# Slots of a decoder layer's step are reassigned, and three of eight expert masks are computed on VectorE

**Profiler page.** One profiled execution on the slowest core, in us unless ns is written; L12 is line 12 of the kernel. 1 busy time (PEld: TensorE's weight loads), 2 busy tenths in 40 slices (PEclk: granted clock), 3 DMA queues, 4 the chain that ended last, 5 costly groups with the idle time before them and its releaser, 6 DMA issues.

```text
span 774.0 us, 15223 instructions
## 1 busy us (share of the span) xinstructions
PE 688.1 (89%) x5442; PEld 485.6 (63%) x5442; DVE 541.5 (70%) x1201; ACT 402.8 (52%) x748; POOL 602.2 (78%) x712
## 2 busy tenths in 40 slices
PE   4464899999999999999999999999999999999882
PEld 1142576767676676767676766767576766767561
DVE  4438578585868687685968686786958686877562
ACT  2250544556565645565565646555564656464442
POOL 8236678888888898988888888988888888953452
PEclk9985699999999999999999999999999999999895
DMA  5883343425353423434343433433253534030000
GB/s 144 234 237 100 86 171 101 155 82 180 104 174 117 166 89 99 158 98 164 96 174 116 174 96 112 144 118 151 90 177 99 174 116 146 30 116 17 0 15 14
DMA packets 57707, 93.50 MB, mean 121 GB/s; under 512 B 5400, under 2 KB 45208, under 8 KB 55576
## 3 DMA queue, kind: packets, MB, share of 16 engines
q1 hardware_dynamic: 57632, 92.53, 36.8%
HBM read 74.95 MB, written 17.04 MB: 119 GB/s over the span
## 4 chain that ended last, share of the span: by engine, by line
PE 65%; DVE 15%; POOL 7%; issue 7%; ACT 3%; DMA 2%; SPq 0%; DVEq 0%; POOLq 0%; ACTq 0%
PE ps_hid L823 8%; PE ps_at L896 7%; PE ps_moe L834 7%; PE ps_hid L825 6%; PE ps_hid L824 6%; PE ps_moe L837 5%; PE ps_moe L835 5%; PE ps_score L879 4%; DVE smax L689 3%; POOL hid_l L445 3%; DVE hid_l L727 2%; PE ps_pf L948 2%; PE ps_at L984 2%; DVE ln_st L713 2%; PE ps_pf L970 2%
## 5 line engine op out<-in xcount | busy, mean ns | idle before, releaser
L564 ACT ACTIVATE hid_h<-hid 128x512 fp32r<-128x512 f32 x256 | 160.0, 632 | 224.1 <-DVE hid L747 223.7
L747 DVE SCALAR_TENSOR_TENSOR hid<-ps_hid,gates 128x512 f32<-128x512 f32 x256 | 176.0, 688 | 101.5 <-POOL hid_l L445 68.4
L445 POOL TENSOR_TENSOR hid_l<-hid,hid_h 128x512 fp32r<-128x512 f32 x128 | 164.6, 1286 | 51.7 <-ACT hid_h L564 32.6
L727 DVE TENSOR_TENSOR hid_l<-hid,hid_h 128x512 fp32r<-128x512 f32 x128 | 98.9, 772 | 32.8 <-ACT hid_h L564 27.4
L417 POOL TENSOR_SCALAR picked<-ge 128x256 f32<-128x256 int32 x128 | 114.9, 898 | 7.0 <-DMA ge<-in_gate_e 1.6
L834 PE MATMUL ps_moe<-hid_h,wout_h 128*128 128x512 f32 x256 | 117.6, 459 | 0.0
L823 PE MATMUL ps_hid<-x1h,win_h 128*128 128x512 f32 x256 | 111.5, 435 | 5.2 <-DVE hid L747 2.4
L419 POOL TENSOR_TENSOR picked<-picked,gw 128x256 f32<-128x256 f32 x128 | 104.1, 813 | 10.7
L837 PE MATMUL ps_moe<-hid_l,wout_h 128*128 128x512 f32 x256 | 103.3, 404 | 2.8 <-POOL hid_l L445 2.2
L825 PE MATMUL ps_hid<-x1l,win_h 128*128 128x512 f32 x256 | 102.2, 399 | 0.0
L824 PE MATMUL ps_hid<-x1h,win_l 128*128 128x512 f32 x256 | 101.8, 398 | 0.0
(11 more groups left out here) (94 smaller groups left out, 985.4 us busy)
## 6 DMA issues: line engine op xcount, KB each, us to landing
gates<-gate_dram SPq DMA_DIRECT2D x16, 2048.0 KB, 7.2
k_stack<-k_dram SPq DMA_DIRECT2D x16, 384.0 KB, 3.7
k_heads<-k_dram SPq DMA_DIRECT2D x64, 96.0 KB
q_stack<-q_dram SPq DMA_DIRECT2D x16, 384.0 KB, 3.7
q_heads<-q_dram SPq DMA_DIRECT2D x64, 96.0 KB
xt<-in_x_t SPq DMA_DIRECT2D x16, 256.0 KB, 3.3
k_dram<-k_parts SPq DMA_DIRECT2D x16, 256.0 KB, 2.0
q_dram<-q_parts SPq DMA_DIRECT2D x16, 256.0 KB, 2.0
```

The lines of the kernel that those rows point to most:

```text
L445: nc.gpsimd.tensor_tensor(hid_l[:, c % HB, :], hid[:, c % HB, :], hid_h[:, c % HP, :].bitcast(F32), ALU.subtract).then_inc(low_odd, 1)
L564: nc.scalar.activation(hid_h[:, c % HP, :], hid[:, c % HB, :], ACT.Copy).then_inc(high_done, 1)
L727: nc.vector.tensor_tensor(hid_l[:, c % HB, :], hid[:, c % HB, :], hid_h[:, c % HP, :].bitcast(F32), ALU.subtract).then_inc(low_even, 1)
L747: nc.vector.scalar_tensor_tensor(out=hid[:, c % HB, :], in0=ps_hid[c % 2][:], scalar=0.0, in1=gates[:, s.eu, c // 2, :], op0=ALU.max, op1= ...
```

**Old kernel.**

| | before |
|---|---|
| median of three runs | 773.53 us (772.37 to 776.37) |
| the profiled execution's own time | 775.82 us |
| its span in the trace | 774.0 us |
| TensorE busy | 688.1 us, 89% |
| VectorE busy | 541.5 us, 70% |
| ScalarE busy | 402.8 us, 52% |
| GpSimd busy | 602.2 us, 78% |
| mean granted TensorE clock | 0.961 of full speed |
| 135 to 650 us: TensorE, VectorE, GpSimd busy | 496.47, 387.39, 451.84 of 515 us |
| 0 to 135 us: TensorE busy | 90.59 us |
| 45 to 90 us: granted TensorE clock | 0.58 |

**Reference program.**

```python
H, hd, E = 16, 8, 8
def attn(x):                                    # x: (128, 64, 128)
    q, k, v = (proj(W, b) for W, b in ((Wq, bq), (Wk, bk), (Wv, bv)))
    scores = einsum('bqhd,bkhd->bhqk', q, k) / sqrt(hd) + alibi_bias
    return einsum('bld,ed->ble', softmax(scores) @ v, Wo) + bo
def experts(x, weights, ensembles):             # weights, ensembles: (128, 64 k, 64 tokens)
    h = relu(einsum('edi,bsi->bsed', proj_in, x))          # 8 experts x 256
    o = einsum('eid,bsed->bsei', proj_out, h)
    gate = einsum('bks,bkse->bse', weights, one_hot(ensembles, E))
    return einsum('bsei,bse->bsi', o, gate)
def ffn(x):
    idx = argmax(log_softmax(logits) - log(-log(u)))
    return x @ W[idx] + b[idx]
x = layernorm(x + attn(x))
x = layernorm(x + experts(x, ctx, itok))
x = layernorm(x + ffn(x))
```

**Patch.** Tables of slots are replaced: the logits lie in slots 2 to 5 (before 2, 4, 6, 8), with their exponentials in the same slots but the last one, in 6; the values' product in slot 1 (3); the products of probabilities and values in 3, 4 and twice in 6 (3, 6, 7, 9); the normalisations in 4 and 6 (6, 10); scores in 6 to 12 (9 to 15), their maxima in 6 to 14; keys in 8 (9), queries in 10 and 11 (11 and 12); the turning of the attention's output and its projection in 8 and 9 (11, 12), the sum behind it in 9; x1 is scaled in 11, turned in 13 and its low part taken in 15 (14, 15, 15). The gate rows are turned in slot 2 and kept in slot 4 (both 1). Three of the eight masks, each a comparison and a product on GpSimd, become one fused instruction each on VectorE in slot 3. Step -1 no longer has a table of its own for the logits.

```diff
-ROWS_SLOT = 1
-PICK_SLOTS = {1: (0, 1), 2: (2,), 4: (3, 4), 6: (5, 6), 8: (7,)}
-TREE_SLOTS = {8: (0,), 11: (1,), 12: (2, 3), 14: (4,)}
-GATE_SLOT = 14
-SCORE_SLOTS = {9: (0,), 10: (1,), 11: (2,), 13: (3, 4), 14: (5,), 15: (6, 7)}
-MAX_SLOTS = {10: (0,), 11: (1,), 12: (2,), 13: (3,), 14: (4, 5, 6), 15: (7,)}
-LOGIT_SLOTS = {2: (0, 1), 4: (2, 3), 6: (4, 5), 8: (6, 7)}
-FIRST_LOGIT_SLOTS = {2: (0, 1), 3: (2, 3), 5: (4, 5), 7: (6, 7)}
-WEIGH_SLOTS = {3: 0, 6: 1, 7: 2, 9: 3}
-NORM_SLOTS = {6: 0, 10: 1}
+ROWS_SLOT = 2
+PICK_AT = (0, 1, 2, 4, 6)
+PICKV_AT = (3, 3, 3)
+PICKP, PICKV = 5, 3
+TREE_AT = (8, 10, 13, 13, 13)
+GATE_SLOT = 15
+SCORE_AT = (6, 6, 7, 8, 10, 10, 11, 12)
+MAX_AT = (6, 6, 8, 9, 10, 10, 12, 14)
+LOGIT_AT = (2, 2, 3, 3, 4, 4, 5, 5)
+EXP_AT = (2, 2, 3, 3, 4, 4, 5, 6)
+WEIGH_AT = (3, 4, 6, 6)
+NORM_AT = (4, 6)
...
-K_SLOT, Q_SLOT, V_SLOT = 9, 11, 3
-KL_SLOT, QL_SLOT = 9, 12
-X2_SLOT, X2T_SLOT, FFN_SLOT, SUM_SLOT, STAT_SLOT, Y_SLOT = 3, 5, 7, 7, 8, 12
-RSTD1_SLOT, X2B_SLOT, RSTD2_SLOT, RSTD0_SLOT = 3, 4, 11, 12
-VAR1_SLOT, X1_SLOT = 2, 14
-EO_FIRST = (3, 5, 10, 13)
-HIGH_LAST = (4, 10, 13)
+K_SLOT, Q_SLOT, V_SLOT = 8, 10, 1
+KL_SLOT, QL_SLOT = 9, 11
+X2_SLOT, X2T_SLOT, FFN_SLOT, SUM_SLOT, STAT_SLOT, Y_SLOT = 4, 5, 7, 7, 8, 15
+RSTD1_SLOT, X2B_SLOT, RSTD2_SLOT, RSTD0_SLOT = 2, 7, 9, 10
+VAR1_SLOT, X1_SLOT = 2, 11
+EO_FIRST = (3, 5, 11, 13)
+HIGH_LAST = (1, 9)
 LOW_LAST = (5,)
-POOL_FIRST = (1, 3, 11, 13)
-OT_SLOT, WO_SLOT = 11, 12
+POOL_FIRST = (1, 11, 13)
+OT_SLOT, WO_SLOT = 8, 9
+X1T_SLOT, X1L_SLOT = 13, 15
+SUM0_SLOT, VAR0_SLOT, VAR2_SLOT = 9, 10, 9
+KEEP_SLOT = 4
+XB_SLOT = 0
...
@@ GpSimd
-                pool.wait_ge(eq_done, E * s.pb + e + 1)
+                pool.wait_ge(eq_done, PICKP * s.pb + e + 1)
...
                 if n == 0:
-                    pool.wait_ge(picked_done, E * (s.pb + 1))
+                    pool.wait_ge(picked_done, PICKP * (s.pb + 1))
+                    pool.wait_ge(pickedv_done, PICKV * (s.pb + 1))
...
@@ VectorE
+            def pick_expert(s, e):
+
+                if e == PICKP:
+                    if due(s.pb):
+                        dve.wait_ge(gate_done, s.pb)
+                    dve.wait_ge(ld_gate[s.pu], 32 * s.ph + 32)
+                nc.vector.scalar_tensor_tensor(out=picked[:, e, :, :], in0=ge[:, s.pu, :, :], scalar=float(e),
+                                               in1=gw[:, s.pu, :, :], op0=ALU.is_equal, op1=ALU.mult).then_inc(pickedv_done, 1)
...
@@ TensorE
                     if s.attend:
-                        for j in (FIRST_LOGIT_SLOTS if s.fixed == -1 else LOGIT_SLOTS).get(c, ()):
+                        for j in due_at(LOGIT_AT, c):
                             logit(s, j)
```

More of the change, by code:

```diff
@@ L74, with due_at @@
 SETUP_END = 30
-K_SLOT, Q_SLOT, V_SLOT = 9, 11, 3
-KL_SLOT, QL_SLOT = 9, 12
-X2_SLOT, X2T_SLOT, FFN_SLOT, SUM_SLOT, STAT_SLOT, Y_SLOT = 3, 5, 7, 7, 8, 12
-RSTD1_SLOT, X2B_SLOT, RSTD2_SLOT, RSTD0_SLOT = 3, 4, 11, 12
-VAR1_SLOT, X1_SLOT = 2, 14
-EO_FIRST = (3, 5, 10, 13)
-HIGH_LAST = (4, 10, 13)
-LOW_LAST = (5,)
-POOL_FIRST = (1, 3, 11, 13)
-OT_SLOT, WO_SLOT = 11, 12
+K_SLOT, Q_SLOT, V_SLOT = 8, 10, 1
[5 more added lines that the diff above has]
+HIGH_LAST = (1, 9)
+LOW_LAST = (5,)
+POOL_FIRST = (1, 11, 13)
[4 more added lines that the diff above has]
+XB_SLOT = 0
+MH_SLOT, ML_SLOT = 0, 2
+def due_at(table, c):
+    return [n for n, slot in enumerate(table) if slot == c]
 class Step:
@@ L243, in decoder_layer @@
         picked_done = sem("picked_done")
+        pickedv_done = sem("pickedv_done")
         tree_done = sem("tree_done")
@@ L368, in step @@
                     sp.dma_start(xt[:, s.au, :], x_t[s.t + 3]).then_inc(ld_xt[s.au], 16)
-                    sp.wait_ge(picked_done, E * s.pb)
+                    sp.wait_ge(picked_done, PICKP * s.pb)
+                    sp.wait_ge(pickedv_done, PICKV * s.pb)
                     sp.dma_start(gw[:, s.au, :, :], gate_w[s.t + 3]).then_inc(ld_gate[s.au], 16)
@@ L456, in step @@
                     pool.wait_ge(ld_xtok[s.au], 16 * s.ah + 16)
-                    nc.gpsimd.tensor_tensor(xtok[:, s.au, :, :], xtok[:, s.au, :, :],
-                                            attn_bias.unsqueeze(1).broadcast_to([P, NT, D]), ALU.add).then_inc(xb_done, 1)
                 for c in range(SLOTS):
+                    if s.attend and c == XB_SLOT:
+                        nc.gpsimd.tensor_tensor(xtok[:, s.au, :, :], xtok[:, s.au, :, :],
+                                                attn_bias.unsqueeze(1).broadcast_to([P, NT, D]), ALU.add).then_inc(xb_done, 1)
                     if s.experts and c % 2 == 0 and c > 0 and c - 1 in POOL_FIRST:
@@ L470, in step @@
                     if s.project:
-                        for e in PICK_SLOTS.get(c, ()):
+                        for e in due_at(PICK_AT, c):
                             pick_expert(s, e)
-                        for n in TREE_SLOTS.get(c, ()):
+                        for n in due_at(TREE_AT, c):
                             sum_gates(s, n)
@@ L579, in step @@
                         nc.scalar.activation(turned[:], ps_moe[:], ACT.Copy).then_inc(moe_done, 1)
-                    if s.attend and c == ROWS_SLOT:
+                    if s.attend and c == KEEP_SLOT:
                         keep_rows(s)
@@ L594, in step @@
                     if s.attend:
-                        for j in (FIRST_LOGIT_SLOTS if s.fixed == -1 else LOGIT_SLOTS).get(c, ()):
+                        for j in due_at(EXP_AT, c):
                             exps(s, j)
@@ L609, in step @@
                         setup_logs()
-                    if s.attend and c == 15:
+                    if s.attend and c == X1T_SLOT:
                         act.wait_ge(pe_x1t, s.ab + 1)
@@ L734, in step @@
                         dve.wait_ge(ln_stat[1], s.fb + 1)
-                    if s.finish and c == STAT_SLOT + 1:
+                    if s.finish and c == VAR2_SLOT:
                         dve.wait_ge(ln_stat[2], s.fb + 1)
-                    if s.attend and c == WO_SLOT + 1:
+                    if s.attend and c == VAR0_SLOT:
                         dve.wait_ge(ln_stat[0], s.ab + 1)
@@ L769, in step @@
                         (setup_more if c == 5 else setup_choice if c == 7 else setup_ffn)()
-                    if s.attend and c in NORM_SLOTS:
-                        normalise(s, NORM_SLOTS[c])
+                    if s.project:
+                        for n in due_at(PICKV_AT, c):
+                            pick_expert(s, PICKP + n)
+                    if s.attend:
+                        for n in due_at(NORM_AT, c):
+                            normalise(s, n)
                     if s.finish and c == SUM_SLOT:
@@ L785, in step @@
                     if s.project:
-                        for j in MAX_SLOTS.get(c, ()):
+                        for j in due_at(MAX_AT, c):
                             maximum(s.pb, j)
-                    if s.attend and c == WO_SLOT:
+                    if s.attend and c == SUM0_SLOT:
                         dve.wait_ge(pe_op, s.ab + 1)
@@ L793, in step @@
                         stats(0, s.ab)
-                    if s.attend and c == 15:
+                    if s.attend and c == X1L_SLOT:
                         dve.wait_ge(x1h_done, s.ab + 1)
@@ L973, in step @@
                     if s.attend:
-                        for j in (FIRST_LOGIT_SLOTS if s.fixed == -1 else LOGIT_SLOTS).get(c, ()):
+                        for j in due_at(LOGIT_AT, c):
                             logit(s, j)
-                    if s.attend and c in WEIGH_SLOTS:
-                        weigh(s, WEIGH_SLOTS[c])
+                    if s.attend:
+                        for j in due_at(WEIGH_AT, c):
+                            weigh(s, j)
                     if s.attend and c == OT_SLOT:
@@ L989, in step @@
                     if s.project:
-                        for j in SCORE_SLOTS.get(c, ()):
+                        for j in due_at(SCORE_AT, c):
                             score(s.pb, s.pu, j)
```

**Forecast.** TensorE was taken to set the pace, with only its idle time to win: 773.5 - 10.8 (gate rows) - 4 (maxima) - 4 (set-up) + 5 (VectorE's packed queue) = about 760 us, range 749 to 772 us.

**Outcome.** Run time went down by 4.3%.

| | before | after |
|---|---|---|
| median | 773.85 us (772.37 to 776.37) | 741.86 us (739.62 to 742.0) |
| ratio, 95% interval | | 0.957 (0.955 to 0.959) |
| the profiled execution's span | 774.0 us | 739.9 us |
| mean granted TensorE clock | 0.961 | 0.973 |

With one more run of the kernel before its median is 773.85 us. The kernel became 4.3% faster, 32 us, where 13.5 us were forecast. The profiled executions took 775.8 and 741.8 us, so their spans lie 34.1 us apart, a little more than the medians. The head of the page of after, columns as before: busy us, share of the span, instructions.

What follows compares the result with a forecast made beforehand.

Steps and rivals of the forecast that it cites:

- TensorE's idle time as the measure of what can be won: In the steady steps TensorE sets the pace; only its idle time, 10.8 us for gate rows and 5.6 us for maxima, is winnable.
- I count all 10.8 us as gained: Gate rows in slot 2, behind a hidden product and two logits, no longer wait for VectorE's round trip: 10.8 us gained.
- Scores and maxima: In the steps, scores spread over slots 6 to 12 should free about 4 of the 5.6 us waited for maxima.
- The masks: Three masks leave GpSimd; VectorE pays about half of 688 ns for each, some 1.1 us per step, from average idle time.
- VectorE's packed queue: Packed slots 6 and 9 make the next gated product late; TensorE may wait 0.3 us per step, 5 us over 15 steps.
- the rival for a slower kernel: VectorE's queue in slots 6 to 10 delays TensorE 1.6 us per step, 24 us, ending at 779 us; slower: chance 0.15.
- The set-up: Output projection ahead of the weights' set-up saves about 5 us, normalisation and maxima cost 2, values' product saves 1: net 4.

**Why the prediction was right in its direction and too small by more than half.**

**The main cause.** The kernel was forecast at 760 us, 749 to 772 us, and took 741.9 us. 28.0 us of the 34.1 us by which the profiled span fell were won in 14 steps, in the middle of the run 2.4 us in each (42.9 to 40.5 us, between the transposes of the maxima of successive steps), in which TensorE has the same products to do. The cause is that waits of TensorE for other engines were taken away together: for the gate rows (1.1 us per step by starts), for maxima and what is queued behind them (1.3 us), and, kept from arising, for the low parts that GpSimd makes. No single move gives the gain. The runs show it: the gate rows moved alone gave 0.3 us per step (771.5 us against 773.9 us before), the rows and the values' product together 0.7 us (766.9 us against 775.1 us). The whole change with only scores and maxima late in the step took 751.9 us, so their early place is worth 1.0 us per step and 10 us there. The three masks moved to VectorE alone gave nothing per step (42.9 us; 771.8 us against 775.1 us, by the fill and the end); in the whole change, all eight masks on GpSimd cost 1.2 us per step and 16 us (758.0 us). These parts are not to be added up: the masks' 1.2 us are the room that the other moves need. The gate rows were not put back into the whole change, so their share in it is not shown.

**The step that failed: TensorE's idle time as the measure of what can be won.** The prediction took the idle time of the profile, 10.8 us for the gate rows and 5.6 us for maxima over some 14 steps, as all that the steps could give, counted 14.8 us and took 5 us off for new waits. The steps gave 28.0 us. Idle time was too small a measure, because the ends of matmuls are modelled: over 12 steps at a granted clock of 1.00 in both kernels the time fell by 27.2 us, of which 13.9 us were idle time and 13.3 us were recorded as TensorE's busy time, with as many products. (Some 5 to 6 us of the latter may be three runs of small products fewer per step, an estimate given below; the rest is waiting that was recorded as work.) Starts show it. Between the transposes of the experts' result and those of the gate rows 1.49 us passed, where the four transposes take about 0.4 us when nothing is waited for; that is 1.1 us lost, and the profile calls 0.83 us of it idle. Around the scores and the maxima's transposes 1.3 us were lost per step, and the profile calls 0.3 to 0.5 us of it idle. So by starts the kernel before lost 2.4 us in each step, 34 us in 14, where its idle time showed 16.4 us. The Trainium skill, Perfetto Trace Analysis, section Tensor Engine Instruction (MATMUL, LD_WEIGHTS), says that the profiler estimates a matmul's end from the size of the instruction. The busy time of this case agrees: 13.3 us less in those 12 steps, for 4080 and 4082 matmuls.

**"I count all 10.8 us as gained": with the rows alone 2.5 us were.** The prediction took the wait ahead of the gate rows for a round trip of its own that goes once the rows stand a slot later. The round trip over VectorE was no limit of its own. With the rows moved alone, a wait of 9.3 us in 13 steps appeared ahead of the first logits in place of 10.8 us ahead of the rows, and the kernel gained 0.4%. The logits' operands come 5.8 us behind the maxima's transposes, by way of ScalarE, VectorE and a DMA, and the rows' wait had lain inside that latency. It pays more with work for TensorE put into it: with the values' product in slot 1 as well, 0.8 to 1.0 us long, the step lost another 0.4 us and the kernel took 8.2 us less than before. That this is not far from 10.8 us is luck. The prediction listed that product for the set-up alone, and there rightly asked what a wait could hold, but not in the steps.

**Scores and maxima: expected about 4 us, measured 10 us.** The term was mis-sized: it went by the idle time of 5.6 us, and the gaps between starts make 1.3 us per step. (The 10 us are measured in the whole change, by putting scores and maxima back late; the kernel before with them alone moved was not run.) Maxima in slot 14 and 15 hold up more than the scores behind them: they are ahead of x1's low part in VectorE's queue, and so of the next block's first hidden product. That product started 0.72 us behind the maxima's transposes before, 0.65 us with the scores late, and 0.36 us in the changed kernel. At the weight loads of the scores the waits for maxima from 300 to 600 us come to 10.9 us before (3.1 us at the matmuls themselves), to 7.7 us with the scores late (none at the matmuls), and to none in the changed kernel.

**The masks: their price was near, their worth was missed.** Forecast were 1.1 us of VectorE's time per step; the instruction takes 465 ns, 1.4 us for three. That GpSimd's relief could matter did not enter the sum, since TensorE waited for its low parts hardly at all. With all eight masks on GpSimd in the shorter step it is busy 90% of the time, and TensorE stands idle for its low part for 0.7 us once per step, 9.3 us in 13 steps. GpSimd was busy 88% in the kernel before too, so the share alone does not tell; and the eight masks lay in other slots than before, so the placement has an unmeasured part in this.

**VectorE's packed queue: forecast 5 us, and as the rival for a slower kernel 24 us.** A wait of about the forecast size appeared, but at another place, so the size is luck: the key product waits for the FFN's sum, 2.1 us by the profile's idle time, 0.33 us per step by starts, about 5 us in all. The forecast place, the hidden products, shows 1.9 us in 565 us. The rival did not come: slot 9's nearly 5 us of VectorE's work did not hold up the hidden products. That the two hidden banks and the lighter slots around it absorb them is my reading; no run tried it alone.

**The set-up: forecast 4 us, measured 0.8 us.** The prediction let the attention's projection go ahead of the FFN's set-up and the residual sum follow it at once. Behind the FFN's set-up 5.3 us were won, as forecast (from the key's low part to the end of x1's low part 14.8 us before, 9.5 us after). But that set-up ends 4.5 us later, and not 2 us: 3.4 us arise already in step -2, where the scores in slot 6 make TensorE wait 7.8 us for the DMA of q_stack (3.7 us before) ahead of the projections of the next block. This wait was missing from the prediction.

**Runs of small products.** Large products are those of the experts, 512 columns each; a run is what stands of other products between two of them. The change has 14 runs per step, before there were 17. The prediction did not look at this. With six runs more and the same products the kernel took 764.0 us, which is 0.12 to 0.17 us per run besides the waits that came with them. The three runs saved are then worth 0.4 to 0.5 us per step, 5 to 7 us (an estimate from that run, since they were not tried alone). The Trainium skill, TensorEngine Tiling (Array Packing), section Key Properties, says that "Changing tiling mode (not just tile) drains the TensorE". The trace agrees where a mode can be seen to change: ahead of logits, scores and weighted values, which use 64 columns, the last large product takes 0.33 us, and ahead of the values', query and FFN products, which use 128, it takes 0.23 us like any other. On leaving a run about 0.1 us is lost behind products of 128 columns too (0.31 us), where no such change is seen, so a change of mode is not the whole price.

**The end.** 5.3 us were won behind the last maxima, which the prediction did not treat. Before, TensorE waited 1.77 us for GpSimd's low part of chunk 13 of block 14, and ran at half clock for 12 products soon after; in the changed kernel TensorE's waits for GpSimd's low parts from 640 to 700 us, the same stretch of work, come to 0.4 us. In the kernel with late scores the end is as short as in the changed one (86.7 us and 86.3 us behind the last maxima's transposes, 91.6 us before), so it does not hang on the scores; with all masks on GpSimd it is 87.0 us, so hardly on the masks. The stretch at half clock has a part of its own: with the gate rows alone moved the wait of 1.77 us and one of 0.82 us behind it are there too, the clock stays at full speed, and the end takes 89.0 us, 2.7 us less than before. Which of the other moves shortened the rest was not tried.

**Still open.** Between the kernel with rows and values' product moved (766.9 us) and the whole change with late scores (751.9 us) lie 15 us, 9.7 us in the steps and 4.6 us at the end. Of the 4.6 us some 2.4 us are the stretch at half clock, 12 products 0.20 us longer each, which the first of the two kernels shows as well. For the rest, the merged logits and runs, the earlier attention output and x1, the tables that order low parts and expert products within a slot, and the masks were not separated.

**What to carry to other kernels.**

In a pipelined step, measure a wait of TensorE from start to start of the groups around it, and ask which latency it lies in before counting it as won: a wait that is inside a longer latency comes back in front of its end, unless independent work is put there. An engine that keeps nobody waiting today can be the limit of the shorter step, so its load belongs into the sum of the whole change even where the move alone is worth nothing. Put small products side by side rather than between large ones: here each separate run cost 0.1 to 0.2 us.

**What the runs showed of the hardware.**

- Leaving a run of small products costs TensorE about 0.1 us, and entering it as much where its products use 64 columns of the array: a float32r product of 512 columns gives way after 0.23 us among its kind, after 0.33 us ahead of a product of 64 columns, and after 0.34 us if it is the first behind a logit. None of this shows as idle time.
- The fused mask on VectorE took 465 ns in the mean (median 417 ns) for 256 elements per partition from two operands in SBUF; the gated product, 512 elements with one operand in PSUM, took 688 ns. Half of the latter was too low an estimate.
- At the end of the kernel before, the granted clock fell to half behind a wait of 1.77 us and one of 0.53 us: the same products then start 0.43 us apart where 0.23 us is the rule, the lower of the two levels, 1.2 GHz against 2.4 GHz. The two waits do not settle it: with the gate rows alone moved there are waits of 1.77 and 0.82 us at the same place, the granted clock is 1.00 from 713.5 to 725.2 us, and the products start 0.23 us apart. TensorE's timeline of before, and then of the kernel with the gate rows alone moved:

```profile
719.35 0.49 PE L837 MATMUL ps_moe<-hid_l,wout_h 128*128 128x512 f32 x1 [1.77 <-POOL hid_l L445]
...
722.07 0.76 PE L823 MATMUL ps_hid<-x1h,win_h 128*128 128x512 f32 x1 [0.53 <-issue]
...
725.19 0.63 PE L835 MATMUL ps_moe<-hid_h,wout_l 128*128 128x512 f32 x1
725.62 0.63 PE L837 MATMUL ps_moe<-hid_l,wout_h 128*128 128x512 f32 x1
```

```profile
715.78 0.49 PE L837 MATMUL ps_moe<-hid_l,wout_h 128*128 128x512 f32 x1 [1.77 <-POOL hid_l L445]
...
718.50 0.47 PE L823 MATMUL ps_hid<-x1h,win_h 128*128 128x512 f32 x1 [0.82 <-ACT x1h L612]
...
719.94 0.39 PE L834 MATMUL ps_moe<-hid_h,wout_h 128*128 128x512 f32 x1
720.17 0.39 PE L835 MATMUL ps_moe<-hid_h,wout_l 128*128 128x512 f32 x1
```
